# Second edge phase of a graph network: the attention logit goes through TensorE in four pieces, and the last chunk is finished in two parts

### What is the reference?

```python
h_edge = ((atom[src] + bond) @ W).reshape(-1, 2, 64)
h_node = (atom @ W).reshape(-1, 2, 64)
el = jnp.einsum('ehd,hd->eh', h_edge, attn_l)
er = jnp.einsum('nhd,hd->nh', h_node, attn_r)
s = el + er[dst]
s = jnp.where(s > 0, s, 0.2 * s)
smax = jax.ops.segment_max(s, dst, num_segments=N)
ex = jnp.exp(s - smax[dst])
denom = jax.ops.segment_sum(ex, dst, num_segments=N)
alpha = ex / denom[dst]
ft = jax.ops.segment_sum(h_edge * alpha[..., None], dst, num_segments=N)
```

### What was edited?

The setup keeps the folded attention vector as a 128x4 matrix `el_w` (two edges by two heads) instead of a vector laid over all partitions. In the edge phase ScalarE lays bonds out, and VectorE adds them, in four pieces of 8, 8, 8 and 4 columns. TensorE turns two edges of a piece at a time (a 128x128 transpose), ScalarE moves the turned tile to SBUF, and TensorE multiplies it by `el_w`; VectorE's product and reduction are gone. The last chunk is done in two parts: columns 0 to 15, and columns 16 to 27. Each is scored, weighted, scanned and laid out, and the first is stored by itself.

```diff
         self.w1_heads = keep("w1_heads", [2 * FD, FD])
-        self.attn_l = keep("attn_l", [P, 2, FD])
+        self.el_w = keep("el_w", [P, 4])
         self.attn_r = keep("attn_r", [FD, 2])
...
             e.wait_ge(p.loaded, p.loads)
-            e.tensor_copy(att_wide[:, :, :], bcast(p.att_cols[:, 0:2], 2, P)).then_inc(to_pe, 1)
+            e.sem_inc(to_pe, 1)
+            e.memset(p.el_w[:, :], 0.0)
...
-            e.tensor_copy(p.attn_l[:, :, :], ps_b[:, 0:2, 0:FD])
+            for n in range(2):
+                e.tensor_copy(p.el_w[n * FD:(n + 1) * FD, 2 * n:2 * n + 2], ps_b[n * FD:(n + 1) * FD, 2, 2:4])
             e.tensor_copy(p.attn_r[:, :], ps_b[0:FD, 2, 0:2])
...
             for k in range(2):
-                e.matmul(ps_b[:, k, 0:FD], att_wide[:, k, :], w1_t[:, k, :], start=True, stop=True)
+                e.matmul(ps_b[:, 2, 2 + k:3 + k], w1_t[:, k, :], p.att_cols[:, k:k + 1], start=True, stop=True)
             for k in range(2):
-                ins_ = e.matmul(ps_b[0:FD, 2, k:k + 1], w1_t[:, k, :], p.att_cols[:, 2 + k:3 + k],
+                ins_ = e.matmul(ps_b[:, 2, k:k + 1], w1_t[:, k, :], p.att_cols[:, 2 + k:3 + k],
                                 start=True, stop=True)
             ins_.then_inc(from_pe, 1)
...
     rows = 17
+    wide = 2 * QUAD
+    pieces = [(first, min(first + wide, J)) for first in range(0, J, wide)]
+    per, each = 2 * len(pieces), len(pieces)
     with ExitStack() as ctx:
         g = [ctx.enter_context(nc.sbuf_tensor(f"g{b}", [P, J, FD], F32)) for b in (0, 1)]
         ph = EdgePhase(p, 1, ctx, p.x_tables[0], lambda b, j: g[b][:, j, :], J // QUAD)
         bond = [ph.sb(f"bond{b}", [P, J, FD]) for b in (0, 1)]
-        product = ph.sb("product", [P, J, 2, FD])
-        bond_banks = ph.ps("bond_ps", [P, 4, 512])
-        bond_ps = bond_banks.rearrange("p n f -> p (n f)")[:, 0:J * FD].rearrange("p (j f) -> p j f", f=FD)
+        tile_t = [ph.sb(f"tile_t{u}", [P, QUAD, P]) for u in (0, 1)]
+        bond_banks = [ph.ps(f"bond_ps{u}", [P, 512]) for u in (0, 1)]
+        bond_ps = [bank.rearrange("p (j f) -> p j f", f=FD) for bank in bond_banks]
+        t_banks = [ph.ps(f"t_ps{u}", [P, 512]) for u in (0, 1)]
+        t_ps = [bank.rearrange("p (k n) -> p k n", n=P) for bank in t_banks]
+        logits = ph.ps("logits", [P, 512])[:, 0:2 * J].rearrange("p (j h) -> p j h", h=2)
         decay = ph.ps("decay", [P, 2, 512])[:, :, 0:rows * (J + 1)].rearrange("p h (f j) -> p h f j", f=rows)
-        attn_l = ph.in_bank(2 * FD).rearrange("p (h d) -> p h d", h=2)
-        dots = ph.in_bank(J * 2).rearrange("p (h j) -> p h j", h=2)
-        damped = dots
+        damped = ph.in_bank(J * 2).rearrange("p (h j) -> p h j", h=2)
         joint = ph.sb("joint", [P, 2, J])
-        bonded, bond_used = ph.sem("bonded"), ph.sem("bond_used")
+        bonded, added, turned = ph.sem("bonded"), ph.sem("added"), ph.sem("turned")
+        moved, scored = ph.sem("moved"), ph.sem("scored")
         er = ph.sb("er", [P, p.edges_pp, 2])
         er_in = ph.sem("er_in")
         ph.split = FD + 1 + 17
-        chained = Chained(ph, bond_banks[:, 0, :], bond_banks[:, 1, :], bond_banks[:, 2, :])
+        ph.cut, ph.cut_laid, cut_summed = 2 * wide, ph.sem("cut_laid"), ph.sem("cut_summed")
+
+        def cut_decay(more):
+
+            n = 1 + (J - ph.cut if more else ph.cut)
+            flat = decay.rearrange("p h f j -> p h (f j)")[:, :, 0:rows * n]
+            return flat.rearrange("p h (f j) -> p h f j", j=n)
+
+        chained = Chained(ph, t_banks[0], t_banks[1], bond_banks[0])
         block = ctx.enter_context(nc.Block(no_gpsimd_drain=True))
 
         @block.sync
@@ -1192,80 +1208,170 @@
             ph.gpsimd(e)
             chained.gpsimd(e)
 
+        @block.tensor
+        def _(e):
+            e.sem_inc(scored, 2)
+
+            def turn(i, b, k):
+                first, end = pieces[k]
+                m = b * each + k
+                e.wait_ge(added, at(i, per, m + 3))
+                e.wait_ge(moved, at(i, per, m + 1))
+                for j in range(first, end, 2):
+                    last = e.transpose(t_ps[k % 2][:, (j - first) // 2, :],
+                                       g[b][:, j:j + 2, :].rearrange("p j f -> p (j f)"), p.ident[:, :])
+                last.then_inc(turned, 1)
+
+            def multiply(i, b, k):
+                first, end = pieces[k]
+                e.wait_ge(moved, at(i, per, b * each + k + 3))
+                for j in range(first, end, 2):
+                    last = e.matmul(logits[:, j:j + 2, :].rearrange("p j h -> p (j h)"),
+                                    tile_t[k % 2][:, (j - first) // 2, :], p.el_w[:, :], start=True, stop=True)
+                last.then_inc(scored, 1)
+
+            with e.Fori(0, ph.rounds) as i:
+                for b in (0, 1):
+                    for k in range(each):
+                        turn(i, b, k)
+                        multiply(i, b, k)
+            chained.tensor(e)
+
+        @block.scalar
+        def _(e):
+            e.sem_inc(moved, 2)
+
+            def lay_bond(i, b, k):
+                first, end = pieces[k]
+                if k == 0:
+                    ph.wait_attrs(e, i, b, 1)
+                e.wait_ge(added, at(i, per, b * each + k + 1))
+                e.activation(bond_ps[k % 2][:, 0:end - first, :], bond[b][:, first:end, :], ACT.Copy)\
+                    .then_inc(bonded, 1)
+                if k == each - 1:
+                    e.drain().then_inc(ph.attr_free[b], 1)
+
+            def move(i, b, k):
+                first, end = pieces[k]
+                n = (end - first) // 2
+                e.wait_ge(turned, at(i, per, b * each + k + 1))
+                e.wait_ge(scored, at(i, per, b * each + k + 1))
+                e.activation(tile_t[k % 2][:, 0:n, :], t_ps[k % 2][:, 0:n, :], ACT.Copy).then_inc(moved, 1)
+
+            def move_and_lay(i, b, k):
+                move(i, b, k)
+                if k + 2 < each:
+                    lay_bond(i, b, k + 2)
+
+            def chunk(i, b, following):
+                for k in range(each):
+                    move_and_lay(i, b, k)
+                for k in (0, 1):
+                    lay_bond(*following, k)
+                ph.exponentials(e, i, b, decay)
+
+            for k in (0, 1):
+                lay_bond(0, 0, k)
+            with e.Fori(0, ph.rounds - 1) as i:
+                chunk(i, 0, (i, 1))
+                ph.lay_out(e, i, 0)
+                chunk(i, 1, (i + 1, 0))
+                ph.lay_out(e, i, 1)
+            i = ph.rounds - 1
+            chunk(i, 0, (i, 1))
+            for k in (0, 1):
+                move_and_lay(i, 1, k)
+            ph.lay_out(e, i, 0)
+            ph.exponentials(e, i, 1, cut_decay(0), 0)
+            for k in (2, 3):
+                move(i, 1, k)
+            e.wait_ge(cut_summed, 1)
+            ph.lay_out_cut(e, lambda to, of: e.activation(to, of, ACT.Copy))
+            ph.exponentials(e, i, 1, cut_decay(1), 1)
+            ph.lay_out_first(e)
+            chained.scalar(e)
+
         @block.vector
         def _(e):
+            e.sem_inc(added, 2)
             ph.clear_carries(e)
             e.memset(decay[:, :, :, 0], 0.0)
-            e.tensor_copy(attn_l, p.attn_l[:, :, :])
-            e.sem_inc(bond_used, 1)
             e.wait_ge(er_in, 16)
             for n in range(2):
                 e.tensor_tensor_scan(out=er[:, :, n], data0=p.same[:, :], data1=er[:, :, n], initial=0.0,
                                      op0=ALU.mult, op1=ALU.add)
             e.drain()
-            with e.Fori(0, ph.rounds) as i:
+
+            def add(i, b, k):
+                first, end = pieces[k]
+                for c in range(first // QUAD, end // QUAD):
+                    ph.wait_part(e, i, b, c)
+                e.wait_ge(bonded, at(i, per, b * each + k + 1))
+                rows_now = g[b][:, first:end, :]
+                e.tensor_tensor(rows_now, rows_now, bond_ps[k % 2][:, 0:end - first, :], ALU.add)
+                e.drain().then_inc(added, 1)
+
+            def score(i, b, upto, now, er_now):
+                e.wait_ge(scored, at(i, per, b * each + upto + 2))
+                e.tensor_tensor(joint[:, :, now], logits[:, now, :].rearrange("p j h -> p h j"),
+                                er[:, er_now, :].rearrange("p j h -> p h j"), ALU.add)
+                e.drain()
+                e.tensor_scalar(damped[:, :, now], joint[:, :, now], 0.2, None, ALU.mult)
+                e.drain()
+                e.tensor_tensor(ph.score[:, :, now], damped[:, :, now], joint[:, :, now], ALU.max)
+
+            def chunk(i, b):
+                for k in range(each):
+                    add(i, b, k)
+                score(i, b, each, slice(0, J), rows_of(i, b, J))
+                ph.carry_values(e, i, b)
+                ph.running_softmax(e, i, b)
+                ph.wait_weights(e, i, b)
+                rows_now = g[b][:, :, :].rearrange("p j d -> p d j")
```

(49 more changed lines are left out.)

### Where does the old version spend its time?

The page is one execution under the profiler, slowest core; times in us unless marked ns, Lnnn a source line. Parts: engine busy times, 40 slices in busy tenths (PEclk is TensorE's granted clock), DMA queues, the critical chain, the costliest instruction groups (busy, mean ns, idle before and its releaser), DMA issues. The chain is left out here.

```text
span 8998.7 us, 65857 instructions
## 1 busy us (share of the span) xinstructions
PE 2848.4 (32%) x15715; PEld 2534.4 (28%) x15715; DVE 4722.7 (52%) x6666; ACT 3350.1 (37%) x4637; POOL 6635.0 (74%) x6997
## 2 busy tenths in 40 slices
PE   3000000000200000000036666666655555555555
PEld 1000000000200000000026666666654555555555
DVE  5366565666747777777745444444545222222224
ACT  0123222232512223232224555555545444444442
POOL 6777777777677777777757777777766777777776
PEclk6555555555555555555558888888875555555555
DMA  9233333333123333333323343434422333333332
GB/s 360 82 109 105 112 107 109 109 110 113 34 78 102 114 102 112 104 106 110 98 81 127 129 138 125 138 129 130 137 86 53 98 88 96 90 90 96 88 98 75
DMA packets 366487, 982.76 MB, mean 109 GB/s; under 512 B 163828, under 2 KB 173582, under 8 KB 351652
## 3 DMA queue, kind: packets, MB, share of 16 engines
q1 hardware_dynamic: 135572, 667.06, 20.1%
q0 software_dynamic: 224608, 290.88, 14.0%
q10 hardware_dynamic: 6192, 23.73, 0.7%
HBM read 582.50 MB, written 398.69 MB: 109 GB/s over the span
## 5 line engine op out<-in xcount | busy, mean ns | idle before, releaser
L771 POOL DMA_INDIRECT comb<-x_table,edge_ix x1512 | 1431.5, 947 | 460.6 <-issue 460.6
L771 POOL DMA_INDIRECT se<-x_table,edge_ix x1512 | 1428.5, 945 | 460.7 <-issue 460.7
L771 POOL DMA_INDIRECT g<-x_table,edge_ix x1512 | 1428.2, 945 | 460.6 <-issue 460.6
L771 POOL DMA_INDIRECT qv<-qv_table,edge_ix x1484 | 1401.9, 945 | 452.1 <-issue 452.1
L889 DVE TENSOR_TENSOR_SCAN edge_val<-edge_bank,edge_val 128x464 f32<-128x464 f32 (+1 forms) x715 | 687.4, 1031 | 1414.1 <-ACT edge_val L1597 1407.6
L899 ACT ACTIVATE edge_sums<-edge_val 128x1904 f32<-128x1904 f32 (+3 forms) x219 | 1108.1, 5060 | 0.0
L842 ACT ACTIVATE edge_bank<-edge_weight_arg 128x112 f32<-128x112 f32 (+3 forms) x169 | 38.6, 228 | 2116.5 <-DVE edge_decay_arg L833 2116.5
L1565 PE MATMUL h_ps<-w_hidden,edge_comb_t 97*128 97x128 f32 x3136 | 760.0, 422 | 200.2 <-ACT edge_comb_t L1592 200.2
L1565 PEld LDWEIGHTS h_ps<-w_hidden,edge_comb_t 97*128 97x128 f32 x3136 | 700.0, 327 | 236.9 <-ACT edge_comb_t L1592 236.1
L889 DVE TENSOR_TENSOR_SCAN edge_val<-edge_decay,edge_val 128x493 f32<-128x493 f32 (+1 forms) x672 | 714.0, 1131 | 13.4
L1026 PE MATMUL edge_k_ps<-ident,edge_fix_wide 128*128 128x128 f32 x8 | 2.1, 441 | 2094.3 <-DVEq L986 2094.3
(11 more groups left out here) (417 smaller groups left out, 8740.5 us busy)
## 6 DMA issues: line engine op xcount, KB each, us to landing
sums<-edge_sums SPq DMA_DIRECT2D x56, 1848.0 KB, 7.1
sums<-edge_sums SPq DMA_DIRECT2D x55, 1792.0 KB, 7.2
sums<-edge_sums SPq DMA_DIRECT2D x56, 1008.0 KB, 4.4
sums<-edge_sums SPq DMA_DIRECT2D x55, 924.0 KB, 3.8
edge_k<-k_edges SPq DMA_DIRECT2D x56, 896.0 KB, 4.7
edge_bond<-in_edge_attr SPq DMA_DIRECT2D x56, 896.0 KB, 8.3
edge_eh<-in_edge_attr SPq DMA_DIRECT2D x56, 896.0 KB
edge_qr<-in_edge_attr_n SPq DMA_DIRECT2D x56, 896.0 KB
```

The lines of the kernel that those rows point to most:

```text
L771: e.indirect_dma_start(self.gather_into(u, j), None, self.gather_from, bass.IndirectOffsetOnAxis(ap=now[:, j:j + 1], axis=0))\
```

### How long did it take before?

| what | page of the profile |
|---|---|
| GpSimd (POOL) busy | 6635.0 us, 74% of the span |
| VectorE (DVE) busy | 4722.7 us, 52% |
| ScalarE (ACT) busy | 3350.1 us, 37% |
| TensorE matmul (PE) busy | 2848.4 us, 32% |
| mean granted TensorE clock | 0.592 of full speed |
| stores of 1848 KB, issue to landing | 7.1 us in the median |

### What happened to the run time?

The kernel now needs 1.2% more time.

The changed kernel takes 9101.62 us in the median of six runs (9099.74 to 9108.13), the kernel before 8997.8 us (8994.08 to 8999.52): a ratio of 1.0118, with a 95% interval of 1.0105 to 1.0131. Forecast were 8986 us. The profiled span is 9108.4 us; it was 8998.7.

A forecast was written before the change was run, and what follows sets the result against it. GpSimd's gathers were taken to bound the second edge phase, so only the last chunk counted: -10 us for its earlier end and -2.5 us for the smaller store, -12.5 us in sum, giving 8986 us, 8 in 10 between 8976 and 8994.

The forecast's parts named there:

- GpSimd sets the pace, at 35.0 us a chunk.: Second edge phase: 1512 gathers at 945 ns, 0.30 us between, 35.0 us per 28, waiting only for GpSimd's own issue.
- Taking the product and the reduction from VectorE only lengthens its idle time.: The 55 earlier chunks: removing two instructions of 3.9 us each only adds to VectorE's 7.35 us idle before each chunk.
- The wait behind ScalarE's layout.: Last chunk: first part's scores ready near 4493, but ScalarE first lays out the previous chunk (6.65 us), to about 4497.5.
- The trips through TensorE.: Last chunk, second part: two additions and one trip through TensorE and ScalarE take 3.2 us.
- The strongest way to the other side: Each chunk: row buffers released beyond 35 us, 0.5 us for each of 56 chunks, 9015 us; slower by over 0.2%: 0.07.
- The end in two parts gains 12.5 us.: Last chunk: about 4520.5 where before 4530.7, counted as -10 us, and a last store 2.5 us faster.
- Part one's scans: Last chunk, first 16 columns: weighting 3.6 us and scans 4.9 us end near 4506.
- part two: Last chunk's remaining columns: additions, trip, score, softmax, weighting, scans and layout end at about 4520.5.
- The term for the smaller last store: End of the second edge phase: last store of 792 KB instead of 1848 lands some 2.5 us faster, at most 3.3.

### Why was the prediction wrong?

I forecast 8986 us, since what VectorE does in the 55 earlier chunks would stay hidden behind GpSimd's gathers. Measured were 9101.62 us against 8997.8. The main cause: VectorE's loop of one chunk grew from about 27.6 us of its own (35.0 us less 7.4 us idle) to 37.06 us, and so passed the 35.0 us that GpSimd needs for 28 gathers. GpSimd then waited for row buffers in 43 chunks, 0.8 to 3.2 us each, and its idle time among these gathers rose from 460.6 to 551.2 us. The chunks are longer by 2.1 us each, and what GpSimd did not lose at once, VectorE was behind at the end: 92 us up to the last gather and 17 us behind it. With the pieces alone, and the last chunk whole, the kernel took 9104.76 us, so the loss comes with the logits' way through TensorE and not with the cut of the last chunk.

Point by point:

- **GpSimd sets the pace, at 35.0 us a chunk.** Right for the kernel before, and a gather still takes 945 ns in the changed one, as forecast. That GpSimd goes on setting the pace did not hold. The Trainium skill ("Perfetto Trace Analysis", the section "DMA Instruction — SWDGE (GPSIMD)") says that the slice of such a DMA ends when its descriptors are made, not when its data has moved. The traces agree: slices of 0.945 us, data landed 2.4 us after the issue in the median.
- **Taking the product and the reduction from VectorE only lengthens its idle time.** This is the step that failed. I took off 7.8 us and put nothing in their place but the additions. In the trace the stretch from the first addition to the first scoring step went from 10.2 us to 19.6 us, although VectorE's instructions take only 2.5 us of it: three waits of 7.36, 2.61 and 6.87 us replaced two instructions. VectorE's busy time in the whole profile fell from 4722.7 to 4320.3 us while the kernel became slower.
- **The wait behind ScalarE's layout.** For the last chunk I let the exponentials wait for the layout of the chunk before, 4.5 us, and VectorE did sit idle 4.1 us there. I did not see that in the loop the same layout (6.7 us) stands ahead of the moves, and with them ahead of the bond copy for the third addition. With that layout put behind the next chunk's moves the kernel took 8993.17 us. That run's trace also lacks the 26 table loads of 1.28 us, which stood ahead of the first move in every other chunk; a chunk without one took 36.30 us in the changed kernel, so the loads alone do not explain the loss. The Trainium skill ("TensorE: Matmul & The Clock Gate", "Architectural detail", the paragraph on engine queue depths) calls ScalarE's queue strictly first in, first out. The trace agrees: a tile turned by 3528.9 us was moved at 3534.86, behind the layout and the load.
- **The trips through TensorE.** I put the last part's two additions and its trip at 3.2 us; from its first addition to the scores it took 6.5 us. A full piece takes 3.5 us from move to move: 0.65 us until the multiplication of its eight tiles starts, 1.7 us until the next turning does, 1.1 us until the next move. TensorE turned no piece before it had multiplied the last. With the next piece turned ahead of the multiplication, and the layout left where it was, the kernel took 8993.88 us. The waits behind the layout and the table loads were still there. So the loss was a sum on one loop, 2.1 us too long, and shortening either link by more than that ended it. These two runs show the loop, not one guilty instruction.
- **The strongest way to the other side was named with the right place and the wrong size.** It said that ScalarE's moves and TensorE's reads could delay the release of the row buffers beyond 35 us in each chunk, and gave 0.5 us a chunk, 9015 us, and a chance of 0.07. It was 2.1 us a chunk. The limit could be written from rows of the kernel before: the stretch from the first addition to the scores took 10.2 us and VectorE had 7.35 us of slack, so it could grow to 17.5 us at most, and one layout of 6.65 us ahead of the moves takes nearly all of that slack. It took 19.6 us in a chunk with a table load and 18.6 us in one without.
- **The end in two parts gains 12.5 us.** With the pace restored by moving the layout, it gained 5.4 us (33.25 us from the last gather to the closing one, where it had been 38.6). Part one's scans ended 3.8 us later than forecast and part two took 17.9 us to its store instead of 14.5, mostly for the trips. The term for the smaller last store held: 2.4 us, where 2.5 were forecast. The cut put alone on the kernel before gained 5.5 us in the trace, and 8993.33 against 8996.54 us in the medians, within the uncertainty of the ratio (0.9986 to 1.0005). In the changed kernel it gained nothing that can be measured: with the pieces alone the time was 9104.76 us. There VectorE, not the last gather, is late: it began the last chunk at 4600.7 us, 10 us after the last gather had been issued, so the early start on the first 16 columns was worth nothing.

### What carries over to other kernels?

An engine off the critical path has slack in microseconds per turn of the loop, not in busy share. Before its work is moved elsewhere, write down its whole loop with every handover, and what stands ahead of each in the queues of the helpers, and compare that with the pace of the engine that leads. Moving 7.8 us of arithmetic to an idle engine can cost more in waits than it saves, and where a helper has long work that nobody waits for yet, that work belongs behind the short work that the loop waits for.

### What did the runs show of the hardware that I had not expected?

A multiplication by four columns costs TensorE nearly as much as a transpose of 128. From the instructions on the turned tile and on the row tile of the changed kernel (duration in ns: least, median, most):

```profile
L1229 PEld LDWEIGHTS edge_logits<-el_w,edge_tile_t x1512: 285/333/338, 2607.1 to 4582.7; 128*128 128x128 f32 x189
L1229 PE MATMUL edge_logits<-el_w,edge_tile_t x1512: 354/354/376, 2607.1 to 4582.7; 128*128 128x4 f32 x189
```

```profile
L1221 PEld LDWEIGHTS edge_t_ps<-ident,g x784: 179/230/370, 2554.6 to 4628.5; 128*128 128x128 f32 x196
L1221 PE MATMUL edge_t_ps<-ident,g x784: 417/421/477, 2554.6 to 4628.7; 128*128 128x128 f32 x196
```

Each product loads a turned tile of 128x128 as weights for four columns; eight of them follow one another in 1.87 us, 0.23 us each, four transposes in 1.09 us, 0.27 us each. The Trainium skill ("TensorE: Matmul & The Clock Gate", the section on loading the stationary operand) says that the load's time goes by the columns of the stationary operand. No run here varies these columns. The trace shows a step that four moving columns did not make short; but the recorded loads, all of 128 columns, took 333 ns in the median for the products and 230 ns for the transposes, so the columns alone do not set the recorded time.

The busy times of the engines from 2611 to 4500 us in the changed kernel, with the granted clock behind them:

```profile
core 0: us, PE busy (x) PEld busy (x) DVE busy (x) ACT busy (x) POOL busy (x), PEclk, DMA share, GB/s
2611.00:4500.00 1889.00, 515.69 (x2132) 429.89 (x2132) 976.29 (x1276) 651.73 (x738) 1363.00 (x1444) 0.50 0.33 101
```

TensorE was granted 0.50 of full speed (1.2 GHz) throughout this stretch, the same as before, when it was idle there. All its steps in the loop were taken at that, the lower, level; how much of the 2.1 us the higher one would have given back was not measured.
